# A fused graph-convolution and attention layer: the c rows sent ahead of the next keys, half of the second norm's additions one slot later, and one early load of x

## The edit

In each period SyncE issues the two transfers of c for group 0 behind the next batch's queries and ahead of its keys, where they stood behind both. The second half of the second norm's additions is done by VectorE in slot 10 in place of slot 9, except in the period of batch 16. GpSimd's `add_beta` waits, besides, until the three steps of `c_column` for group 0 of the same period are done. The second half of x of batch 2 is loaded at the beginning, behind the weights, into the other half of `o`, and its load in period 0 falls away.

```diff
         def x_tiles(b, h):
-            return o[:, 2:4, :] if b == 0 and h == 1 else x_raw[:, :, :]
+            return o[:, 2 - b:4 - b, :] if b in (0, 2) and h == 1 else x_raw[:, :, :]
 
         def x_ready(b, h):
-            return (x_late, 16) if b == 0 and h == 1 else (x_loaded, 16 * h + 16 if b == 0 else upto(32, b, 16 * h))
+            if b in (0, 2) and h == 1:
+                return x_late, 16 + 8 * b
+            return x_loaded, 16 * h + 16 if b == 0 else upto(32, b, 16 * h) - (16 if b > 2 else 0)
...
                 sp.dma_start(tile[:, :], row.partition_broadcast(P)).then_inc(w_loaded, 16)
+            sp.wait_ge(x_late, 16)
+            sp.dma_start(o[:, 0:2, :], x_v[2][:, 2:4, :]).then_inc(x_late, 16)
...
             def load_x(b, h):
-                if live(b):
+                if live(b) and (b, h) != (2, 1):
...
                 load_stack(minus(i, -1), 0, 0)
+                load_c(i, 0)
                 load_stack(minus(i, -1), 0, 1)
-                load_c(i, 0)
                 load_x(minus(i, -3), 0)
...
-                    if s in ((5, 7) if i == B else (8, 9)):
-                        ln2_add(back, s // 6 if i == B else s - 8)
+                    if s in ((5, 7) if i == B else (8, 10)):
+                        ln2_add(back, s // 6 if i == B else s // 2 - 4)
...
                     wait(pool, ln2_step, upto(LN2_STEPS, minus(b, 2), 16 + 4 * h))
+                    pool.wait_ge(c_step, upto(3 * G, b, 3))
                     tiles = slice(2 * h, 2 * h + 2)
```

## The program it belongs to

```python
def reference(x, adj, w_gcn, b_gcn, w_qkv, w_proj, b_proj, gamma, beta):
    # x (16, 512, 256), adj (512, 512), 8 heads of 32, float32
    deg = adj.sum(axis=1)
    d = where(deg > 0, rsqrt(deg), 0)
    norm_adj = adj * d[:, None] * d[None, :]
    gcn = einsum('nm,bmo->bno', norm_adj, x @ w_gcn) + b_gcn
    y = layernorm(x + gcn)
    q, k, v = split_heads(y @ w_qkv)
    attn = einsum('bhnd,bhmd->bhnm', q, k) * 32 ** -0.5
    attn = softmax(where(adj == 0, -inf, attn))
    o = merge_heads(attn @ v) @ w_proj + b_proj
    return layernorm(y + o + layernorm(o) * gamma + beta)
```

## Where the time went without the edit

| what | value |
|---|---|
| time, median of 3 runs | 948.19 us (948.03 to 949.5) |
| profiled execution | 947.77 us, its span 946.0 us |
| TensorE matmul (PE) busy | 866.4 us, 92% |
| VectorE (DVE) busy | 777.4 us, 82% |
| ScalarE (ACT) busy | 756.1 us, 80% |
| GpSimd (POOL) busy | 133.4 us, 14% |
| DMA, all 16 engines | 71.59 MB, mean 76 GB/s |
| row exponentials L603, idle before them for the row maxima L801 | 82.4 us |
| row scores L458, idle for the copy of c_rows L791 (PE) | 10.7 us |
| transposed scores L482, idle for the transfer of c_rows | 8.4 us |

### One profiled run, no edit

One profiled execution on the slowest core, in us unless ns is written; L12 is line 12 of the kernel. 1 busy time (PEld: TensorE's weight loads), 2 busy tenths in 40 slices (PEclk: granted clock), 3 DMA queues, 4 the chain that ended last, 5 costly groups with the idle time before them and its releaser, 6 DMA issues. The chain is left out here.

```text
span 946.0 us, 15588 instructions
## 1 busy us (share of the span) xinstructions
PE 866.4 (92%) x4684; PEld 556.8 (59%) x4684; DVE 777.4 (82%) x2384; ACT 756.1 (80%) x1875; POOL 133.4 (14%) x114
## 2 busy tenths in 40 slices
PE   5766999999999999999999999999999999979893
PEld 4654656666575666656575666657565665646341
DVE  6675777888889898888989888888989889786865
ACT  4155898888888888888889898888888888888971
POOL 4101010111112021111102011111102111111111
PEclk9987999999999999999999999999999999999997
DMA  5458445273656536274555627265653627355001
GB/s 158 60 72 115 68 67 80 45 104 58 79 90 85 95 52 102 40 105 76 79 91 76 102 43 107 46 90 91 79 91 59 103 43 89 58 69 90 2 24 45
DMA packets 49187, 71.59 MB, mean 76 GB/s; under 512 B 5328, under 2 KB 23760, under 8 KB 49104
## 3 DMA queue, kind: packets, MB, share of 16 engines
q1 hardware_dynamic: 48816, 70.08, 48.2%
q10 hardware_dynamic: 288, 0.52, 0.5%
HBM read 11.27 MB, written 8.39 MB: 21 GB/s over the span
## 5 line engine op out<-in xcount | busy, mean ns | idle before, releaser
L603 ACT ACTIVATE neg_s<-neg_s,neg_max 128x512 f32<-128x512 f32 x512 | 369.8, 724 | 84.2 <-DVE neg_max L801 82.4
L801 DVE CUSTOM_DVE_ANT_0 neg_s<-ps,negmask 128x512 f32<-128x512 f32 x512 | 332.7, 685 | 59.0 <-issue 32.7
L595 ACT ACTIVATE pt<-ps 128x512 f32<-128x512 f32 x512 | 275.1, 593 | 18.0 <-PE ps L482 17.8
L482 PE MATMUL ps<-q_stack,k_stack 98*128 98x512 f32 x512 | 269.1, 583 | 8.6 <-DMA q_stack<-c_rows 8.4
L478 PE MATMUL ps<-negmask_t,ident_b 128*128 128x512 bf16 x512 | 200.2, 391 | 9.0 <-ACT pt L595 9.0
L458 PE MATMUL ps<-k_stack,q_stack 96*128 96x512 f32 x512 | 177.2, 416 | 24.8 <-DVE c_rows L791 10.7
L458 PEld LDWEIGHTS ps<-k_stack,q_stack 96*128 96x128 f32 x512 | 98.6, 193 | 65.5 <-DVE neg_max L801 20.4
L495 PE MATMUL ps<-pt,v 128*32 128x512 f32 x1024 | 124.0, 602 | 0.0
L478 PEld LDWEIGHTS ps<-negmask_t,ident_b 128*128 128x128 bf16 x512 | 49.5, 97 | 125.6 <-issue 72.1
L482 PEld LDWEIGHTS ps<-q_stack,k_stack 98*128 98x128 f32 x512 | 102.9, 201 | 12.6 <-issue 11.9
L603 ACT ACTIVATION_READ_ACCUMULATOR neg_s<-neg_s,neg_max 128x1 f32 x512 | 101.2, 198 | 0.0
(11 more groups left out here) (102 smaller groups left out, 1416.1 us busy)
## 6 DMA issues: line engine op xcount, KB each, us to landing
k_stack<-stage_hi SPq DMA_DIRECT2D x64, 256.0 KB, 7.5
q_stack<-stage_hi SPq DMA_DIRECT2D x63, 256.0 KB, 5.3
q_stack<-stage_lo SPq DMA_DIRECT2D x32, 256.0 KB, 5.6
x_raw<-in_x SPq DMA_DIRECT2D x31, 256.0 KB, 3.6
k_stack<-stage_lo SPq DMA_DIRECT2D x31, 256.0 KB, 9.7
out<-o SPq DMA_DIRECT2D x15, 512.0 KB, 6.0
pt<-in_adj SPq DMA_DIRECT2D x2, 512.0 KB, 4.3
q_stack<-c_rows SPq DMA_DIRECT2D x64, 8.0 KB, 2.7
```

The lines of the kernel that those rows point to most:

```text
L482: nc.tensor.matmul(ps[:, bank, :], k_stack[parity(b)][0:KC, h, m * P:(m + 1) * P], q_stack[parity(b)][0:KC, h, :], start=False, stop=True) ...
L595: nc.scalar.activation(pt[:, (b * UNITS + u) % PT_RING, n, :], ps[:, st_bank(u, n)[0], :], ACT.Exp).then_inc(p_exp, 1)
L603: nc.scalar.activation(neg_s[:, (b * TILES + k) % MS_RING, :], neg_s[:, (b * TILES + k) % MS_RING, :], ACT.Exp, bias=neg_max[:, parity(b), ...
L801: nc.vector.tensor_tensor_reduce(out=neg_s[:, (b * TILES + k) % MS_RING, :], in0=ps[:, SA + (k if k < 4 else k + 1 if k < 20 else k + 2) % ...
```

## On the chip

New time over old: 0.9728, so faster.

The changed kernel took 924.31 us (median, 920.44 to 926.3) against 948.85 us of the kernel before in the same comparison: 24.5 us less, with a ratio of 0.9728, 95% interval 0.9699 to 0.9756. The profiled execution of the changed kernel took 920.44 us with a span of 918.6 us, at the fast end of its runs, so the difference between the two traces, 27.4 us of span, is some 3 us above the difference of the medians.

The account below looks back on a forecast made before the run. No engine was taken as full in the steady periods; VectorE, late in slots 9 and 10, held up the others. 948 us less 12 for slot 9 and 3 for the beginning gave 933 us, range 923 to 944.

Parts of the forecast that it names:

- the beginning: Start of the kernel: TensorE's single 3.9 us stand for c's transfer goes by new order and x load, about 3 us.
- collision with GpSimd: Slot 9: GpSimd's addition of beta holds off VectorE's last step of c; the new wait saves 0.96 us on VectorE.
- two pairs of additions: Slots 9 and 10, VectorE: additions ahead of the copy of c; moving them later brings the copy forward 1.67 us.
- slot 9 term: Steady periods: GpSimd's wait and the later additions save net 0.8 us in each of about 15 periods, 12 us.
- way to the other side: Slots 10 and 11: additions delay maxima, held keys delay next scores; 0.3 us lost per period, 953 us; slower 0.08.

## Afterwards

### Why the prediction was right about the direction and wrong about the cause

The time fell from 948.85 to 924.31 us, where 933 us was forecast with a range of 923 to 944. The time lies in the range, but the reasons given for it were mostly not those that the runs show, and that it lies there is in part luck. The forecast gave 12 us to two changes of slot 9 (GpSimd's addition of beta waits for c, and half of the second norm's additions come one slot later) and 3 us to the order of the transfers and the load of x. With the order left as it was, all the rest brought 3 to 4 us; the order alone brought 15 us.

**The main cause is the order of the transfers.** With c put back behind the next batch's keys, and everything else of the change kept, the kernel took 945.44 us: 21 of the 24.5 us are gone. With the order alone changed in the kernel before it took 934.37 us, 15 us less than before. Here c is the column of row maxima and sums that the transposed scores need, and a period is the 16 slots of one batch. In the old order c's 8 KB were issued 6 to 7 us after the first of 768 KB of keys and landed just behind the last of those (469.5 us against 469.0 in the period looked at): TensorE's matmul that needs c started 12.0 us after the first issue of the keys when c was issued 7.3 us behind them, and 12.1 us after it when c was issued 5.7 us behind them. The new order brings c's median time to landing from 2.7 to 1.8 us over both head groups (from 4.1 to 1.8 us for head group 0 in that period), c lands 2.6 us before it is needed, and nothing waits for it in the steady periods.

**The step that failed: slot 9 was taken as the limit, and c's transfer as a matter of the beginning.** The prediction said that VectorE, late in slots 9 and 10 by a collision with GpSimd (0.96 us) and by two pairs of additions (1.67 us), holds up every period, worth 0.8 us each, and that the transfer order is worth 3 us once. The lateness was there. But behind it lay a second limit in almost the same place, which the list of waits hid: before the change, c landed just as TensorE came for it (0.1 us ahead of its matmul in that period), so hardly any wait for it was recorded, 2.2 us in 11 periods. With both slot 9 parts made and the old order, that wait came up to 12.3 us in the same 11 periods, and the period fell only from 53.85 to 53.73 us.

| what is changed in the kernel before | one period | profiled span | median |
|---|---|---|---|
| nothing | 53.85 us | 946.0 us | 948.85 us |
| slot 9 parts and the x load, not the order | 53.73 us | 941.4 us | 945.44 us |
| the order alone | 53.47 us | 931.6 us | 934.37 us |
| everything | 52.70 us | 918.6 us | 924.31 us |

The two limits stand side by side: 0.12 us a period for one remedy, 0.38 for the other, 1.15 for both. The slot 9 term of 0.8 us per period was of the right size (53.47 - 52.70 = 0.77), but it is only paid out once c travels ahead of the keys.

**The two remedies of slot 9 are not a sum.** The prediction added 0.96 us for the collision and 1.67 us for the additions, less what did not fit. With the collision left in (the last step of c takes 1.13 us again) and the additions later, the kernel took 923.43 us. With the additions left in slot 9 and no collision it took 921.53 us. With neither remedy and the new order it took 934.37 us, and TensorE stood 0.80 us for the copy of c in each of the 11 periods. Either remedy gives the copy of c enough room, and the second one gives nothing: VectorE had 0.95 us of idle time in slot 10 with the collision still in and the additions later. The cause of the collision was read rightly: once GpSimd waits for the three steps of c, the longest last step falls from 1.14 to 0.18 us. The Trainium skill says in "SBUF — State Buffer", section "SBUF: two separate sides", that a VectorE operation with two SBUF inputs and a GpSimd operation that reads SBUF take the shared pair of ports as an exclusive lock, one blocking the other for the whole instruction. The trace agrees: the step of 0.17 us, a tensor_tensor, ended 0.03 us after GpSimd's 1.29 us operation.

**The beginning was mis-sized.** Forecast were about 3 us for the wait of 3.9 us. In the traces the stretch up to the second group's copy of batch 1 is 8.1 us shorter with the order alone and 11.7 us with everything. A wait of 3.9 us cost 6.7 us, as TensorE's granted clock stood at half, 1.2 GHz, for 5.5 us behind the stall (0.85 and 0.81 on average from 85 to 95 and from 95 to 105 us, matmuls of 0.63 us in place of 0.40), and at 1.00 throughout in the same stretch with the order alone. The remaining 3.6 us between the two kernels are not ascribed; the first copy of c came at 85.0 us with the order alone and at 80.8 us with everything, and from 65 to 82 us the granted clock was 0.70 in the one execution and 0.90 in the other. The x load, named as part of this term, has no share that shows: with it undone the kernel took 923.17 us.

**The way to the other side did not happen.** The forecast named as its main risk that the additions in slot 10 and the keys held behind c would delay what follows. The additions did bring back a wait of ScalarE, 0.92 us where it was 0.46, and the last of the keys now lands 10 us ahead of the first row scores that read them, where it was near 15 us, but no steady period waits for them.

**What c waits for.** Issued from GpSimd's queue, with the keys and one load of x still ahead of it on SyncE's, c took 6.4 us to land and the kernel 959.85 us. So it is not only its place in SyncE's queue. Nor is it GpSimd's way of issuing: in the last batch of the same kernel, which has no next keys ahead, c landed from the same queue in 1.7 us. Most of the wait lies ahead of c's own data: its first packet moved 5.5 us after the issue there, 4.0 us with the old order on SyncE's queue, and 1.1 to 1.2 us where no keys were ahead. The Trainium skill says in "DMA: Bandwidth & Descriptors", section "Queues, rings and completion order", that a transfer's semaphore increment lands only after every earlier write of the same DMA engine, across its queues. That bears only on the time behind c's last packet, 1.1 us from GpSimd's queue with the keys ahead and 0.5 us in the last batch: the run agrees with the rule, does not prove it, and shows that it is the smaller part.

### What to carry to other kernels

A small transfer on the critical path belongs ahead of the large ones, by its time of issue: c's 8 KB behind 768 KB of keys took 5.8 us to land on the same queue and 6.4 us on another, and 1.8 us ahead of them. A wait that the profile lists at nearly zero can still be a limit: look when a transfer lands against when it is wanted, and if they coincide, expect that repairing an engine in front of it pays next to nothing by itself (here 0.12 us a period, against 0.77 with the transfer repaired too). Two remedies of one lateness are not to be added up; ask how much room the first one leaves.

### What the runs showed of the hardware

The time at which c was there did not follow its time of issue: its matmul started 12.0 and 12.1 us behind the first issue of the keys for issues 7.3 and 5.7 us behind it. Its packets stood behind those of the keys even from another engine's queue, where the first moved 5.5 us after the issue, against 1.1 us without keys. A single stall of 3.9 us of TensorE cost 6.7 us, since 5.5 us at 1.2 GHz followed it. A GpSimd addition of 1.29 us stretched a VectorE operation on 16 columns from 0.17 to 1.14 us; the row maxima of VectorE, which read PSUM and SBUF, took 0.67 us in the shadow of the same kind of addition, as elsewhere.
